# Softmax denominators in spare value columns, and a rank table stacked over 128 rows

## The chip, the cores and the metric

The kernel runs on one core of one Trainium2 chip. The metric is the device time of one execution in microseconds (us); the time before is the median of three runs. The engines are called PE (TensorE, matmuls; PEld is its weight loads), VectorE (DVE in the rows), ACT (ScalarE), GpSimd (POOL) and SP (SyncE, which issues most DMAs).

## What is computed

The reference is two transformer layers over x of shape (16, 256, 128): 16 sequences of 256 tokens, 16 heads of 8 dimensions.

```python
# layer 0
xn = _layernorm(x)
x = x + attn0(xn) + moe0(xn)          # attn0: causal, scores clipped to -10..10; moe0: one expert per token
# layer 1
xn = _layernorm(x)
x = x + attn1(xn) + moe1(xn)

def attn1(x, ...):                    # 38 offsets: 0..32, 48, 64, 96, 128, 192
    scores = einsum('bhnd,bhond->bhno', q, K_all) * scale + pos_bias     # invalid offsets: -inf
    out = einsum('bhno,bhond->bhnd', softmax(scores), V_all)
    gate = sigmoid(x @ Wgate.T + bgate)
    return flat(out) * gate @ Wout.T + bout
```

`moe1` sends each token to its two best of eight experts (128 to 512 to 128, exact Gelu) and adds a shared expert.

## The kernel before, in words

The whole program is written by hand, one instruction list for each engine, with semaphores between them; no planner orders anything, and each engine runs its list in order. `NS` = 8 steps per layer, two sequences (`n` = 2s and 2s+1) per step. `P` = 128, `T` = 256, `BLK` = 64, `PAIRS` = 8 pairs of heads, `VW` = 32, `DK` = 8.

**Attention of one sequence.** Scores stand transposed, keys on the rows: a pair of heads fills 128 rows, head 0 in rows 0 to 63 and head 1 in 64 to 127. The causal blocks of all pairs are packed into five units of 128x1024 (`UNITS`). Layer 0: `score` (L1518, PE), `exps` (L1256, ACT), `clip` (L668, VectorE), `weigh` (L1527, PE). Layer 1: `score1` (L1710, PE), `add_bias` (L914, VectorE, adds `key_table`, the bias by offset with -1e30 where there is none), `exps1` (L1363, ACT), `weigh`.

**`weigh` and `finish`.** `weigh(n, k)`, k = 0, 1, 2, multiplies the unit's exponentials by a stationary 128x32 f32 block. For `part` 0 it is `vals`, the values of one pair, which sit in columns 0 to 15 or 16 to 31 by the pair's parity, zeros elsewhere; for `part` 1 it is `ones_pad`, ones in the same places, which gives the softmax denominator, repeated over the 8 dimensions of its head. Both parities add into the same 32 rows of `psN[u]` (u = n mod 2): columns 0 to 255 are the numerators, 256 to 511 the denominators. Four groups of 32 columns stand beside each other in the array. `finish(u, n)` (L679, VectorE) then divides. Layer 0: a reciprocal of 128x256 (L689) and a product (L693). Layer 1: denominators times 1 + exp(-gate) (L684), reciprocal (L687), product. `eg` holds exp(-gate), which `gate_out` (L1348) computes on ACT. `out_project` (L1554, PE) multiplies by the output weights `wT1[:, 3]`, and `add_out` (L695, VectorE) adds to x. `weigh(n, 0)` waits for `heads_done` of sequence n-2, since `psN` has two buffers.

**The maxima of layer 1.** Before the scores of a sequence, `rank(m, i)` (L1721, PE) computes the same scores with queries on the rows (L1742, bf16, 64x64 tiles, one for each head) and adds the bias by offset with identity matmuls (L1748, and L1751 for unit 4). The bias table is split into two bf16 parts, `query_parts[:, k]`, k = 0, 1, each 128 rows x 8 pairs x 256; stationary is the 128x128 `ident16`, so there are two matmuls for each cell. `maxima` (L932, VectorE, L936) reduces each half unit, `negate` (L939) makes the negative maxima, `turn_maxima` (L1755, PE) turns them, `maxima_out` (L1354, ACT) and `load_maxima` (L320, DMA) put them as three more rows under the queries (51 rows at L1512). On VectorE `finish` of the previous sequence stands between `add_bias(n, 1)` and `maxima(m, 3)`.

**The tables.** GpSimd makes the query table in step 1 of layer 0 (`split_tables`, L500): it waits for the DMAs of `load_table` (L328, SP; head 0 to rows 0 to 63, head 1 to 64 to 127), reverses the key table, and makes part 0, the rest and part 1 of the query table. `table_step` counts its four operations; `rank(0, 0)` waits for 4. Behind it on GpSimd stands `scatter0` (L512), 32 indirect DMAs that send layer 0's tokens to their experts, which waits for VectorE's `slots0` (L795 to 810).

**At the start** GpSimd clears `vals` (L478) and VectorE fills `ones_pad` (L704 to 710).

## Time and profile before

| | us |
|---|---|
| median of three runs (1043.74 to 1049.31) | 1048.02 |
| the profiled execution | 1051.18 |
| its span, first to last instruction | 1049.4 |
| stage: start and layer 0 before its attention | 0 to 47 |
| stage: layer 0 attention, up to the scatter of tokens | 47 to 159 |
| stage: scatter, then layer 0 experts beside the last attention steps | 159 to 290 |
| stage: gather, projections and first maxima of layer 1 | 290 to 362 |
| stage: layer 1 attention | 362 to 782 |
| stage: layer 1 experts and sums | 782 to 1049 |

The profile is one execution taken by the hardware profiler. Busy time of an engine in a stretch says how full it is; the chain of waits is the work that ended last, followed back from the end, and says whose time sets the end. L12 is line 12 of the kernel, a shape is partitions x elements, and matmul forms such as 128*32 are rows times columns of the array. PEclk is the granted TensorE clock, 1.00 being 2.4 GHz and 0.50 being 1.2 GHz.

### The profile page before, as it was taken

How to read it: one execution, taken by the hardware profiler on the slowest of the kernel's cores; microseconds unless marked ns; L12 is line 12 of the kernel's file. 1: busy time of each engine (PE TensorE's matmuls, PEld its weight loads, DVE VectorE, ACT ScalarE, POOL GpSimd, SP SyncE). 2: the span in 40 equal slices, each digit the busy share in tenths (PEclk: the TensorE clock that was granted, in tenths of full speed). 3: DMA queues.
4: the chain of work that ended last, by engine and by line, in shares of the span. 5: the costliest groups of instructions: out<-in, count | busy, mean ns of one | idle time of the engine just before them, and what ended most of it. 6: DMA issues, size and time to landing. Idle time of an engine off the chain costs nothing.

```text
span 1049.4 us, 26009 instructions
## 1 busy us (share of the span) xinstructions
PE 824.4 (79%) x10514; PEld 602.2 (57%) x10514; DVE 596.1 (57%) x1360; ACT 355.5 (34%) x589; POOL 308.5 (29%) x315
## 2 busy tenths in 40 slices
PE   3575978738874788888988888989868999999980
PEld 1354856526642465555755555666647888887650
DVE  3488588817662677777657777777642222221432
ACT  3553244514532133243222322232233333333320
POOL 5235017833164131301010102777000000002775
PEclk8588698969985788898978888888879999999995
DMA  6967455657118424424230606241013666663222
GB/s 184 200 152 175 101 111 117 144 115 182 54 42 179 84 72 86 121 54 131 48 76 3 122 3 109 73 115 56 7 48 101 199 189 188 195 193 102 73 81 72
DMA packets 101794, 114.21 MB, mean 109 GB/s; under 512 B 12019, under 2 KB 88288, under 8 KB 98528
## 3 DMA queue, kind: packets, MB, share of 16 engines
q1 hardware_dynamic: 94272, 96.01, 38.4%
q0 software_dynamic: 7424, 16.79, 5.5%
q8 instruction: 74, 1.21, 0.5%
q14 instruction: 24, 0.20, 0.1%
HBM read 71.43 MB, written 46.18 MB: 112 GB/s over the span
## 4 chain that ended last, share of the span: by engine, by line
PE 46%; DVE 18%; POOL 13%; issue 10%; DMA 6%; ACT 4%; SPq 4%; DVEq 0%; POOLq 0%; ACTq 0%
PE psN L1549 10%; POOL tables L619 6%; PE psS L1512 5%; PE psS L1748 5%; PE psN L1933 4%; PE psS L1742 4%; DMA tables<-in_L_ffn_w 4%; POOL x_slots L519 3%; DVE wide_all L928 3%; DVE rden L687 3%; PE psA L1482 2%; PE psS L1923 2%; ACT XN L1210 2%; DVE granules L936 2%; PE psA L1461 2%
## 5 line engine op out<-in xcount | busy, mean ns | idle before, releaser
L1366 ACT ACTIVATE wide_all<-wide_all 128x1024 f32<-128x1024 f32 x80 | 84.5, 1057 | 230.4 <-DVE wide_all L928 211.2
L1549 PE MATMUL psN<-wide_all,vals 128*32 128x192 f32 (+3 forms) x2048 | 134.3, 337 | 12.9 <-DVE wide_all L677 4.9
L936 DVE TENSOR_REDUCE granules<-psS 128x8 f32<-128x512 f32 x160 | 106.2, 685 | 62.9 <-PE psS L1748 60.5
L677 DVE SCALAR_TENSOR_TENSOR wide_all<-wide_all,cap 128x1024 f32<-128x1024 f32 x80 | 101.0, 1278 | 63.9 <-ACT wide_all L1261 62.1
L1512 PE MATMUL psS<-qs,ks 48*64 48x256 bf16 (+7 forms) x2048 | 111.0, 249 | 30.2 <-DVE wide_all L928 19.0
L619 POOL DMA_INDIRECT tables<-y_slots,slots_at x64 | 61.2, 956 | 247.5 <-DMA y_slots<-tables 228.3
L1512 PEld LDWEIGHTS psS<-qs,ks 48*64 48x64 bf16 (+1 forms) x2048 | 89.9, 114 | 68.5 <-issue 27.9
L1549 PE MATMUL psN<-wide_all,ones_pad 128*32 128x192 f32 (+3 forms) x2048 | 125.3, 327 | 0.0
L1742 PE MATMUL psS<-ks,qs 48*64 48x128 bf16 (+3 forms) x1024 | 68.8, 247 | 43.4 <-DVE granules L936 36.8
L1261 ACT ACTIVATE wide_all<-psS 128x1024 f32<-128x1024 f32 x80 | 81.2, 1024 | 63.1 <-PE psS L1512 62.9
L1431 ACT ACTIVATE wide_all<-psS,tables 128x256 f32<-128x256 f32 x160 | 62.9, 475 | 105.2 <-PE psS L1923 56.2
L928 DVE TENSOR_TENSOR wide_all<-psS,tables 128x512 f32<-128x512 f32 (+2 forms) x192 | 86.2, 504 | 19.4 <-PE psS L1512 19.4
L486 POOL CAST q_parts<-q_rest 128x512 bf16<-128x512 f32 x16 | 9.9, 622 | 279.3 <-DVE q_rest L663 213.2
L1549 PEld LDWEIGHTS psN<-wide_all,vals 128*32 128x32 f32 x2048 | 60.2, 118 | 43.3 <-issue 12.1
L1748 PE MATMUL psS<-tables,ident 128*128 128x256 bf16 (+2 forms) x768 | 82.0, 245 | 1.9 <-issue 1.9
L1742 PEld LDWEIGHTS psS<-ks,qs 48*64 48x64 bf16 x1024 | 42.5, 111 | 68.3 <-DVE granules L936 41.9
L1549 PEld LDWEIGHTS psN<-wide_all,ones_pad 128*32 128x32 f32 x2048 | 65.6, 121 | 25.1 <-issue 10.6
L1933 PE MATMUL psN<-tables,wide_all 128*128 128x128 f32 x640 | 79.4, 277 | 0.0
L1923 PE MATMUL psS<-tables 128*128 128x256 f32 x320 | 75.6, 380 | 0.9 <-DVE tables L1121 0.9
L1933 PEld LDWEIGHTS psN<-tables,wide_all 128*128 128x128 f32 x640 | 74.5, 192 | 1.3
L596 POOL DMA_INDIRECT x_slots<-XN,slots_at x64 | 61.7, 965 | 19.4 <-issue 19.4
L1748 PEld LDWEIGHTS psS<-tables,ident 128*128 128x128 bf16 x768 | 55.4, 100 | 18.2 <-issue 3.3
(245 smaller groups left out, 1167.3 us busy)
## 6 DMA issues: line engine op xcount, KB each, us to landing
tables<-in_L_ffn_w SPq DMA_DIRECT2D x80, 256.0 KB, 3.0
qs<-scr_q SPq DMA_DIRECT2D x32, 384.0 KB, 6.4
ks<-scr_k SPq DMA_DIRECT2D x32, 384.0 KB, 9.7
scr_q<-q_parts SPq DMA_DIRECT2D x32, 192.0 KB
scr_k<-k_parts SPq DMA_DIRECT2D x32, 192.0 KB
tables<-x_slots SPq DMA_DIRECT2D x40, 128.0 KB, 2.2
y_slots<-tables SPq DMA_DIRECT2D x40, 128.0 KB, 2.9
scr_q<-q_parts SPq DMA_DIRECT2D x32, 128.0 KB
```

What stands on the lines that cost most here:

```text
L619: pool.indirect_dma_start(picked[:, t, k, :], None, y_slots, bass.IndirectOffsetOnAxis(ap=slots_at[:, k, t:t + 1], axis=0))\
L677: dve.scalar_tensor_tensor(out=to, in0=to, scalar=CLIP_LO, in1=top, op0=ALU.max, op1=ALU.min).then_inc(clipped, 1)
L928: last = dve.tensor_tensor(to[:, :, at:at + width], psS[1][:, :, at:at + width], key_table[:, p0:p0 + 3:2, 0:width], ALU.add)
L936: dve.tensor_reduce(out=granules[:, 16 * i + 8 * w:16 * i + 8 * (w + 1)], in_=psS[0][:, w, :].rearrange("p (g c) -> p g c", c=BLK), axis=A ...
L1261: act.activation(probs[i].rearrange("p (a c) -> p a c", a=2), psS[(UNITS * n + i) % 2][:], ACT.Exp, scale=SCALE).then_inc(exp_done, 1)
L1366: act.activation(probs[i], probs[i], ACT.Exp).then_inc(exp_done, 1)
L1512: last = pe.matmul(ps[r:r + BLK, w, at:at + width], kb[r:r + rows, p, t0 + BLK * b:t0 + BLK * (b + 1)], qb[r:r + rows, p, t0 + BLK * b:t0 ...
L1549: last = pe.matmul(psN[u][VW * g:VW * (g + 1), to:to + width], stationary, probs[i][:, from_:from_ + width], start=(k == 0 and b == 0 and ...
L1742: pe.matmul(psS[0][r:r + BLK, w, at:at + width], qb[r:r + HROWS, p, t0 + BLK * b:t0 + BLK * (b + 1)], kb[r:r + HROWS, p, t0:t0 + width], s ...
L1748: last = pe.matmul(psS[0][:, w, at:at + width], ident16[:], query_parts[:, k, p, T - width:T], start=False, stop=True, skip_group_check=True)
L1923: pe.matmul(psS[u][:, c // 2, c % 2 * SLOTS:(c % 2 + 1) * SLOTS], block_bufs["w1", u][:, c * P:(c + 1) * P], block_bufs["xT", u], start=Tr ...
L1933: last = pe.matmul(psN[u][:, t * D:(t + 1) * D], wide[u][:, c * SLOTS + t * P:c * SLOTS + (t + 1) * P], block_bufs["w2", u][:, c * D:(c + ...
```

## The change

1. `ones_pad` and all its matmuls go. `vals` holds the pair's values in columns 0 to 15 for every pair, and ones in column 16 (rows of head 0) and 17 (rows of head 1). Each parity of pairs has its own half of `psN`: columns 0 to 255 for even pairs, 256 to 511 for odd ones; of each 32 rows 16 are numerators, two are denominators, 14 are zero.
2. `finish` turns `psN` by 32x32 blocks into `heads_T`, so that tokens stand on the rows, takes the reciprocal of the 32 denominators of a row, multiplies in two products with the reciprocal repeated 8 times, and turns the result back. In layer 1 the gate is applied behind that, as (tanh(g/2) + 1) times the heads; the output weights are halved, and ACT computes Tanh in place of Exp. `weigh` now waits for the first transpose of sequence n-2.
3. `query_parts[:, h2]` holds both parts of head h2, part 0 in rows 0 to 63 and part 1 in rows 64 to 127. Stationary is `two_ident`, 128x64, two identities one above the other; a matmul adds both parts of one head and writes 64 rows. GpSimd makes head 0's table in step 1 and head 1's in step 2, with one more load of the table between, and `rank(0, 0)` waits for `table_step` 7.

```diff
             def load_table(to, a, heads_at, done):
-                for h2 in range(2):
-                    sp.dma_start(to[BLK * h2:BLK * (h2 + 1)],
+                for u, h2 in enumerate(heads_at):
+                    sp.dma_start(to[BLK * u:BLK * (u + 1)],
...
-                    load_table(turned_key, 0, key_table_in)
-                    load_table(turned_query, 1, query_table_in)
+                    load_table(turned_key, 0, (0, 1), key_table_in)
+                    load_table(turned_query, 1, (0, 0), query_table_in)
...
+                if s == 1:
+                    sp.wait_ge(table_step, 4)
+                    load_table(turned_query, 1, (1, 1), query_table_in)
...
             for u in range(VB):
-                last = pool.memset(vals[u][:], 0.0)
+                pool.memset(vals[u][:, :, :, 0:2 * DK], 0.0)
+                pool.memset(vals[u][:, :, :, 2 * DK + 2:VW], 0.0)
...
+            def split_query_table(h2):
+                pool.wait_ge(query_table_in, 32 * (h2 + 1))
+                pool.wait_ge(table_step, 3 * h2 + 1)
+                pool.tensor_copy(query_parts[:, h2], backward(turned_query)).then_inc(table_step, 1)
+                pool.wait_ge(table_step, 3 * h2 + 2)
+                pool.tensor_tensor(turned_query, turned_query, backward(query_parts[:, h2]), ALU.subtract).then_inc(table_step, 1)
+                pool.wait_ge(table_step, 3 * h2 + 3)
+                pool.tensor_copy(query_parts[BLK:P, h2], backward(turned_query[BLK:P])).then_inc(table_step, 1)
+                pool.wait_ge(table_step, 3 * h2 + 4)
...
                 if s == 1:
-                    split_tables()
+                    split_key_table()
+                    split_query_table(0)
+                if s == 2:
+                    split_query_table(1)
...
             def finish(u, n):
                 dve.wait_ge(weighed, 3 * n + 3)
+                dve.transpose(heads_T[:].rearrange("p a q r -> p (a q r)"), psN[u][:]).then_inc(heads_turned, 1)
+                dve.wait_ge(heads_turned, n + 1)
+                dve.reciprocal(rden[:], heads_T[:, :, :, 2 * DK:2 * DK + 2].rearrange("p a q h -> p q a h")).then_inc(rden_done, 1)
+                dve.wait_ge(rden_done, n + 1)
+                for a in range(2):
+                    dve.tensor_tensor(divided[:, :, a], heads_T[:, a, :, 0:2 * DK].rearrange("p q (h d) -> p q h d", d=DK),
+                                      bass.AP(tensor=rden[:].tensor, offset=rden[:, :, a, :].offset,
+                                              ap=[[T // 8, P], [4, T // 32], [1, 2], [0, DK]]), ALU.mult).then_inc(divided_done, 1)
+                dve.wait_ge(divided_done, 2 * n + 2)
+                turned = divided[:].rearrange("p q a h d -> p (q a h d)")
                 if layer[0]:
+                    dve.transpose(ungated, turned).then_inc(ungated_done, 1)
+                    dve.wait_ge(ungated_done, n + 1 - B)
                     dve.wait_ge(eg_out, n // 2 - NS + 1)
-                    dve.scalar_tensor_tensor(out=rden[:], in0=eg[n // 2 % 3][:, u * T:(u + 1) * T], scalar=1.0,
-                                             in1=psN[u][:, T:2 * T], op0=ALU.add, op1=ALU.mult).then_inc(gated, 1)
-                    dve.wait_ge(gated, n - B + 1)
-                    dve.reciprocal(rden[:], rden[:]).then_inc(rden_done, 1)
+                    dve.wait_ge(out_ps, n)
+                    dve.scalar_tensor_tensor(out=heads[:], in0=eg[n // 2 % 3][:, u * T:(u + 1) * T], scalar=1.0, in1=ungated,
+                                             op0=ALU.add, op1=ALU.mult).then_inc(heads_done, 1)
                 else:
-                    dve.reciprocal(rden[:], psN[u][:, T:2 * T]).then_inc(rden_done, 1)
-                dve.wait_ge(rden_done, n + 1)
-                if n:
-                    dve.wait_ge(out_ps, n)
-                dve.tensor_tensor(heads[:], psN[u][:, 0:T], rden[:], ALU.mult).then_inc(heads_done, 1)
+                    if n:
+                        dve.wait_ge(out_ps, n)
+                    dve.transpose(heads[:], turned).then_inc(heads_done, 1)
...
-            dve.memset(ones_pad[:], 0.0).then_inc(ones_done, 1)
...
+            for u in range(VB):
                 for h2 in range(2):
+                    rows = slice(BLK * h2, BLK * (h2 + 1))
+                    for h in range(2):
+                        dve.memset(vals[u][rows, :, :, 2 * DK + h:2 * DK + h + 1], float(h == h2))
+            dve.wait_ge(masks_done, 1)
+            for h2 in range(2):
+                rows = slice(BLK * h2, BLK * (h2 + 1))
+                dve.tensor_copy(two_ident[rows, :], ident[rows, rows])
...
-                act.activation(eg[step % 3][:], psA[:], ACT.Exp, scale=-1.0, bias=bqkg[:, 2:3]).then_inc(eg_out, 1)
+                act.activation(eg[step % 3][:], psA[:], ACT.Tanh, scale=0.5, bias=bqkg[:, 2:3]).then_inc(eg_out, 1)
...
                     if n >= 2:
-                        pe.wait_ge(heads_done, n - 1)
+                        pe.wait_ge(heads_turned, n - 1)
                 if k < 2:
-                    cells = [(b, at, [(k + 2 * g, 2 * k + g // 2, g % 2) for g in range(4)]) for b, at in PAIR_BLOCKS]
+                    cells = [(b, at, k, [(k + 2 * g, 2 * k + g // 2, g % 2) for g in range(4)]) for b, at in PAIR_BLOCKS]
                 else:
-                    cells = [(2, None, [(2 * g + j, 4, j) for g in range(4)]) for j in range(2)]
-                for b, at, group in cells:
+                    cells = [(2, None, j, [(2 * g + j, 4, j) for g in range(4)]) for j in range(2)]
+                for b, at, a, group in cells:
                     width = T - BLK * b
-                    for part in range(2):
-                        to = part * T + BLK * b
...
+                    to = a * T + BLK * b
+                    for g, (p, i, w) in enumerate(group):
+                        from_ = w * 2 * T + (p // 2 * P if at is None else at)
+                        last = pe.matmul(psN[u][VW * g:VW * (g + 1), to:to + width], vals[n % VB][:, b, p, :],
+                                         probs[i][:, from_:from_ + width], start=(k == 0 and b == 0), stop=(k == 2),
+                                         skip_group_check=True)
...
-                    pe.wait_ge(table_step, 4)
+                    pe.wait_ge(table_step, 7)
...
+                    if i < 4:
+                        for p, b, at in cells:
+                            width = BLK * (b + 1)
+                            for h2 in range(2):
+                                last = pe.matmul(psS[0][BLK * h2:BLK * (h2 + 1), w, at:at + width], two_ident[:],
+                                                 query_parts[:, h2, p, T - width:T], start=False, stop=True, skip_group_check=True)
+                    else:
+                        for h2 in range(2):
+                            last = pe.matmul(psS[0][BLK * h2:BLK * (h2 + 1), w, :], two_ident[:],
+                                             query_parts[:, h2, w:PAIRS:2, P:T], start=False, stop=True, skip_group_check=True)
```

## Rows read from the trace of the kernel before

**Rows 1.** Busy time by stretch, layer 1 attention; after each engine its instructions, then clock and DMA.

```profile
core 0: us, PE busy (x) PEld busy (x) DVE busy (x) ACT busy (x) POOL busy (x), PEclk, DMA share, GB/s
362.00:782.00 420.00, 353.39 (x5267) 246.03 (x5268) 302.19 (x720) 128.25 (x170) 99.49 (x105) 0.86 0.30 70
```

**Rows 2.** Chain by line: 47-139, 139-226, 226-290, 290-362, 362-782 us.

```profile
by line: PE psN L1549 21.0%; PE psA L1482 12.0%; PE psS L1512 11.6%; DVE wide_all L677 10.1%; ACT wide_all L1261 5.5%; DVE bias_f L846 4.5%; PE psA L1461 4.0%; issue 3.5%; PE psB L1462 2.8%; ACT XN L1210 2.7%; PE psA L1455 2.4%; PE psA L155
...
by line: POOL x_slots L519 40.2%; issue 32.8%; DMA x_slots<-XN,slots_at 7.8%; POOL q_parts L488 4.6%; DMA tables<-x_slots 3.9%; POOL k_parts L488 3.6%; POOL k_parts L486 3.6%; DVE wide_all L677 2.2%; POOL q_parts L486 1.6%; DVE routes L760 
...
by line: PE psN L1549 19.6%; PE psN L1617 12.8%; issue 11.8%; DVE rden L689 11.1%; PE psS L1512 8.2%; DVE tables L820 8.0%; ACT wide_all L1261 6.5%; DMA tables<-x_slots 5.4%; DMA y_slots<-tables 4.2%; PE psB L1609 3.2%; PE psA L1609 3.1%; D
...
by line: POOL acc L545 14.5%; issue 13.3%; PE psS L1748 10.0%; PE psS L1742 7.2%; ACT XN L1210 6.9%; PE psA L1461 5.8%; PE psB L1462 4.7%; POOL rstd L472 4.6%; PE psA L1455 4.6%; PE psA L1780 4.3%; DMA y_slots<-tables 3.8%; DVE X L829 3.2%;
...
by line: PE psN L1549 18.4%; PE psS L1748 10.2%; PE psS L1512 8.9%; PE psS L1742 8.1%; DVE wide_all L928 7.3%; DVE rden L687 6.7%; issue 4.0%; DVE granules L936 4.0%; PE psS L1751 3.5%; PE psB L1558 2.2%; PE psA L1482 2.1%; PE psA L1558 1.8
```

**Rows 3.** Chain, one period of layer 1: start us, us, what.

```profile
424.35 1.76 DVE rden L687
...
426.14 0.42 DVE heads L693
...
429.06 0.97 PE psS L1751 x2
...
434.97 3.34 PE psN L1549 x48
...
439.31 0.55 PE psS L1748 x6
439.86 0.34 PE psS L1742 x6
...
440.75 1.87 PE psN L1549 x48
...
444.95 1.01 PE psN L1549 x32
...
448.38 1.34 DVE wide_all L928 x3
```

**Rows 4.** Busy time by stretch around the same finish; columns as in rows 1.

```profile
423.50:427.20 3.70, 0.00 (x0) 0.00 (x0) 3.63 (x6) 0.26 (x1) 3.36 (x4) 1.00 0.72 192
427.20:437.40 10.20, 10.19 (x100) 6.11 (x104) 8.94 (x37) 3.13 (x6) 4.92 (x5) 0.52 0.44 110
437.40:447.60 10.20, 10.20 (x212) 7.79 (x204) 5.98 (x11) 3.21 (x5) 0.00 (x0) 0.97 0.03 8
```

**Rows 5.** Groups by line and form: weight loads (count | busy us, mean ns | idle before).

```profile
L1748 PEld LDWEIGHTS psS<-tables,ident 128*128 128x128 bf16 x768 | 55.4, 100 | 18.2 <-issue 3.3
L1742 PEld LDWEIGHTS psS<-ks,qs 48*64 48x64 bf16 x1024 | 42.5, 111 | 68.3 <-DVE granules L936 41.9 <-issue 18.5
```

**Rows 6.** Groups by line and form on VectorE, four of different work per element.

```profile
L793 DVE RECIPROCAL rs<-rs 128x32 f32<-128x32 f32 x1 | 0.4, 353 | 0.0
L774 DVE TENSOR_TENSOR routes<-routes 128x128 f32<-128x128 f32 x1 | 0.3, 286 | 0.0
L684 DVE SCALAR_TENSOR_TENSOR rden<-eg,psN 128x256 f32<-128x256 f32 x16 | 6.6, 410 | 2.3 <-PE psN L1549 2.3
L936 DVE TENSOR_REDUCE granules<-psS 128x8 f32<-128x512 f32 x160 | 106.2, 685 | 62.9 <-PE psS L1748 60.5 <-PE psS L1751 2.1
```

**Rows 7.** Groups by line and form on GpSimd: clearing the values, the longest table operation.

```profile
L478 POOL MEMSET vals<- 128x1024 f32 x4 | 3.7, 967 | 2.7 <-ACT XN L1210 2.7
L508 POOL TENSOR_TENSOR tables<-tables 128x2048 f32<-128x2048 f32 x1 | 4.1, 4056 | 0.1
```

**Rows 8.** Instructions in order of time around the scatter's start; in brackets the idle before.

```profile
158.53 0.18 DVE L810 CAST slots_at<-rs 128x32 int32<-128x32 f32 x1
...
159.65 1.27 POOL L519 DMA_INDIRECT x_slots<-XN,slots_at  x1 [18.75 <-issue]
```

**Rows 9.** Busy time by stretch of line L1549 alone: PE, PEld, clock, DMA.

```profile
362.00:782.00 420.00, 96.44 (x2048) 60.90 (x2048) 0.86 0.30 70
```

**Rows 10.** Groups by line on ACT: the table load at the start.

```profile
L1194 ACT ACT_TABLE_LOAD x1 | 1.3, 1283 | 0.8 <-PEq L1974 0.8
```

55 lines of the change are left out of this document (16 added, 39 removed).

## The prediction, made before the change was run

> **What bounds the kernel now.** I read the stages first, then the chain of waits by stage, then one period of it piece by piece. The stages are the rows by stretch: the second layer's attention takes 420 us, 362 to 782, and there PE is busy 353 us and VectorE 302 us, so PE leads with VectorE close behind it [rows 1]. The last 267 us (expert blocks of the second layer) hold nothing that the change touches. By stage and line [rows 2]: in 362 to 782 the value product L1549 has 18.4% (77 us), the rank table L1748 10.2% (43 us) and L1751 3.5% (15 us); L1549 also has 21.0% of 47 to 139 (19 us) and 19.6% of 226 to 290 (12.5 us), and L1748 has 10.0% of 290 to 362 (7 us). Between 139 and 226 the chain is GpSimd's scatter (L519, 40.2%), which the change does not shorten.
>
> One period of the second layer [rows 3]: `finish` ends the previous sequence on VectorE (reciprocal 1.76 us, product 0.42 us), PE waits for the maxima that stand behind it, and then PE carries the chain for 20 us. The reader should see two things there. The denominators are half of each `weigh`, whose three parts take 3.34, 1.87 and 1.01 us. The rank table's two parts take 0.55 us per pair of heads where the scores of the same columns take 0.34 us. Around the same `finish` PE does nothing for 3.7 us, then works the next 10.2 us at a granted clock of 0.52 (1.2 GHz nearly throughout) and the 10.2 us after those at 0.97 [rows 4]. That is why the first `weigh` costs 3.34 us and the second, of the same shape, 1.87.
>
> **The change part by part.** *Denominators.* Every product with `ones_pad` goes; the products with `vals` keep their shape (128 rows, 32 columns, four beside each other). Of 32 x 64 products half are left, so each piece of L1549 on the chain halves: 77 / 2 = 38.6 us in 362 to 782, 19.3 / 2 = 9.7 in 47 to 139, 12.5 / 2 = 6.3 in 226 to 290 [rows 2]. Pieces off the chain give nothing.
>
> *Rank table.* There are as many products as before, but each fills half of the array's columns, and two halves can run beside each other, as the four quarters of L1549 do and as the two heads of L1742 do. The nearest row is L1742 itself: the same six widths (256, 192, 64, twice) take 0.34 us where L1748 takes 0.55 [rows 3], a saving of 0.38 of each piece. That is 0.38 x 43 = 16.3 and 0.38 x 15 = 5.6 us in 362 to 782, and 0.38 x 7.2 = 2.7 us before it [rows 2]. Bounds: 0 if the halves run one after the other, half of each piece (36 us in all) if the column count alone decides. I take the L1742 row because its shapes are the same. The weights still have to be loaded as often, and a load of 64 columns takes 111 ns where one of 128 takes 100 [rows 5]. The Trainium skill speaks against this part (TensorEngine Tiling (Array Packing), Restrictions and Gotchas): column tiling excludes fast weight load. The trace agrees so far as the half-width load is no cheaper. If all 832 loads were uncovered, 11 ns each would take 9 us back and the sum would be 1004 instead of 995; PE loads beside the running products, and I leave it out.
>
> *`finish`.* Before, layer 1 takes about 0.41 + 1.76 + 0.42 = 2.6 us and layer 0 2.2 us, without the first of the three [rows 3]. After, it is a chain of a transpose of 128x512 out of PSUM, a reciprocal of 32 elements, two products of 128 elements, a transpose of 128x256, and in layer 1 the gate's operation. The reciprocal of 128x32 is in the trace with 353 ns, a product of 128x128 with 286, the gate's form with 410 [rows 6]. The trace has no transpose. From below I take the pass over 128x512 of PSUM at 685 ns (L936) and the 0.42 us of 128x256; from above the reciprocal's own slope, (1753 - 353) / 224 = 6.25 ns per element, which gives 3.35 + 1.75 us. I take the lower pair, 1.1 us, because every other single pass in the trace goes at about one element a cycle, and the reciprocal alone does not. Layer 1 is then 0.69 + 0.35 + 0.54 + 0.42 + 0.41 and five gaps of 0.02 = 2.5 us, layer 0 2.1 us: 0.1 us better each, over 16 and 5 finishes on the chain some 2 us. A single page has a price: the Trainium skill (VectorE: DVE Perf Modes, The three transpose paths) gives 311 ns for a 128x128 transpose in bf16; at a cycle per element that is an estimated 0.71 and 0.44 us, and the sum by it would be the same within 1 us.
>
> *Waits.* `weigh` of sequence n waits for the first transpose of n-2 instead of its last operation, which is earlier. The gate's Tanh stands where Exp stood, and the halved output weights cost nothing per step.
>
> *GpSimd and SP.* `vals` is cleared in eight strided pieces instead of four of 967 ns [rows 7], at the start, where the chain passes over it: 0.3 us more by the length of the pieces, up to 4 us if short runs cost double. VectorE gets 13 more small operations there, at most 13 x 0.18 us by the small operations before the scatter [rows 8], beside GpSimd's clearing; I take 0.5 us in all. The second query table adds three operations to GpSimd in step 2, at most 4.06 us each [rows 7], so 12 us. The scatter behind them starts at 159.65, after VectorE's slots at 158.53, and GpSimd was idle for 18.75 us before it [rows 8]: covered. Without that cover the scatter and the expert stage behind it would be late by up to 12 us. SP waits for the fourth table step in step 1; behind that wait stand the two loads of the second table and the next step's `spread`. The step waited for is work that GpSimd already did in the same place, so I put it at nothing.
>
> **How much survives.** In the period of rows 3 the raw saving is 1.67 + 0.93 + 0.50 us of `weigh` and 8 rank pieces, 2 x 0.37 slow (0.38 of 0.97) and 6 x 0.21 fast: 5.1 us. Two things take part of it. First, 2.4 us of it lie in the slow 10.2 us behind `finish`; if that stretch stays as long, half comes back as later work at 1.2 GHz. Second, from the last score to the next `finish` VectorE has 7.8 us of work (six maxima of 0.64, which follow each other closely, two biases of 1.34 and one of 1.3 [rows 3, 6]) in 10.6 us, so of the remaining 2.7 us about 2.0 can be had. That leaves 3.2 of 5.1, or 0.63. The stage's 38.6 + 16.3 + 5.6 = 60.5 us become 38 us. The VectorE floor of 302 us [rows 1] is far below 420 - 38. For 47 to 139 I take 6 of 9.7 (ACT's exponentials follow closely), for 226 to 290 5 of 6.3, for 290 to 362 2 of 2.7 (the maxima are then next).
>
> Sum: 38 + 6 + 5 + 2 + 2 - 0.5 = 52.5 us. The profiled execution took 1051.2 us around its span of 1049.4, 0.3% above the median of 1048.0. From 1051.2 this gives 998.7, and 3 us less in the frame of the median: **995 us**.
>
> **The rivals.** *All of it counts* (the slow stretches shrink with the work, VectorE keeps up): 60.5 + 9.7 + 6.3 + 2.7 + 2 - 0.5 = 81 us, so 967. For it: PE is on the chain without a gap for 20 us. Against it: VectorE's 7.8 us of 10.6.
>
> *A transpose at two cycles per element*: 1.1 us more on each of 21 finishes, 23 us, so 1018. *At the reciprocal's slope* it is 4.0 us more, 84 us, so 1079; this turns slower where a pair of transposes passes 1.1 + 2.5 = 3.6 us. Against both: no single pass in the trace but the reciprocal goes so slowly.
>
> *The clock falls*, on the other side: PE has less to do between the same waits, and the slow stretch behind `finish` lasts until the next one. In 362 to 782 PE is busy 353 us at 0.86, or 304 us of full-speed work [rows 1]. Half of L1549's busy 96 us there [rows 9] and 0.38 of the rank pieces go, 70 us or 60 at full speed, and 244 are left. With the 67 us in which PE is idle, a granted clock of 0.77 gives my 382 us; 0.66 gives 435, the point from which the kernel is slower whatever layer 0 gains; at 0.5, with all idle time filled, the stage takes 488, and the kernel 995 + 106 = 1101. For it: 0.52 behind the 3.7 us gap. Against it: it has come back each time while PE was fed. The Trainium skill (TensorE: Matmul & The Clock Gate, HAM oscillation) says that gaps throw the clock to half and that steady work brings it back; the rows agree, and by that rule a thinner PE is at risk.
>
> *The rank halves run in turn* (that part does not do what it says): 14 of the 38 us and the 2 go, 1010. *Tanh needs another table than Exp*: 16 table loads of 1.28 us [rows 10] on ACT, 0 to 20.5 us, so up to 1016; the Trainium skill (ScalarE: Activation LUTs, Table sets) puts both in one set, and no run here shows it.
>
> **How the numbers follow.** Chances: forecast 0.60, all of it 0.13, two-cycle transposes 0.08, halves in turn 0.06, table loads 0.03, clock 0.06, reciprocal-like transposes 0.04. The range 960 to 1030 takes in all but the last two and some of their edges. A difference of 0.5%, 5 us, is about what a measurement of this kernel can tell from no change. Faster: the first five, 0.90; within it 0.02; slower 0.08, from the last two.
>
> **What would show it.** After the change L1549 should have no rows with `ones_pad` and its pieces on the chain should be near 1.7, 0.94 and 0.5 us; the rank pieces 0.34; the transposes 0.69 and 0.42; `finish` 2.5 us; the granted clock of the attention stage above 0.7; one table load before the Gelu. The prediction is wrong if the pieces shrink so and the stage does not, which would put VectorE or the clock in PE's place, or if a transpose takes over 1.8 us.

## The result, and the profile after the change

The changed kernel takes 1020.88 us, the median of four runs (1019.80 to 1024.12), against 1047.18 us for the kernel before beside it: a ratio of 0.9757, with a 95% interval of 0.9721 to 0.9793. Measured again beside two later experiments (e15 below) it takes 1020.36, a ratio of 0.9688 (0.9660 to 0.9716). The direction was forecast, and 1020.9 lies inside the range of 960 to 1030, but the gain is 26 to 33 us where 52 were forecast.

The span went from 1049.4 to 1018.1 us, so the two profiled executions are 31.3 us apart. By stage (each time is the first start of the line named, before and after):

| stage, up to | before | after | gain in the stage | forecast |
|---|---|---|---|---|
| first scatter of tokens (L519, after L531) | 159.65 | 158.81 | 0.8 | 5.5 to 6 |
| first expert load | 222.86 | 223.33 | -1.3 | 0 |
| last expert store | 288.37 | 285.34 | 3.5 | 5 |
| first bias of layer 1 (L928, after L954) | 363.95 | 358.07 | 2.9 | 2 |
| shared expert (L1900, after L1925) | 781.64 | 750.34 | 25.4 | 38 and most of the 2 of `finish` |
| end of the span | 1049.4 | 1018.1 | 0.0 | 0 |

Two stages hold what is missing: some 5 us ahead of the scatter, some 14 us in layer 1's attention. These are single executions, and where two kernels are alike their stages still differ by some us: the scatter of the kernel before started at 156.43 in another execution (e8 below, alike up to there).

The attention stage by stretch, columns as in [rows 1], first before, then after:

```profile
363.95:781.64 417.69, 351.08 (x5254) 244.80 (x5249) 301.50 (x719) 127.73 (x170) 99.49 (x105) 0.86 0.30 70
```

```profile
358.07:750.34 392.27, 312.26 (x4229) 214.46 (x4225) 302.56 (x767) 127.33 (x169) 99.99 (x105) 0.75 0.31 75
```

VectorE's busy time is the same. PE's fell by 39 us only, because its granted clock fell from 0.86 to 0.75. Busy time times clock is PE's work at full speed: 302 us before, 234 after. The rest of its busy time is what half clock costs, 49 and 78 us; what is left of the stage are PE's waits, 67 and 80 us. So 68 us of work went, and 29 of them came back as slower clock and 13 as waits: 68 - 29 - 13 leaves the 25 us.

The chain of the same stage by line, after (before: the last line of [rows 2]):

```profile
by line: DVE wide_all L954 14.0%; PE psS L1538 8.8%; issue 7.0%; DVE granules L962 6.3%; PE psN L1573 6.0%; PE psS L1766 5.9%; PE psS L1772 4.2%; DMA qs<-mT 3.4%; PE psA L1508 2.7%; PE psA L1805 2.3%; DVE divided L702 2.3%; DVE heads_T L697
```

PE led this list before, with 18.4% for the value product and 10.2% for the rank table. Now VectorE's bias (L954) leads with 14.0% in place of 7.3%, the value product (L1573) has 6.0% and the rank table (L1772) 4.2%. By engine, over the whole span, the page of the profile has for the chain, before and after:

```profile
PE 46%; DVE 18%; POOL 13%; issue 10%; DMA 6%; ACT 4%; SPq 4%; DVEq 0%; POOLq 0%; ACTq 0%
```

```profile
PE 36%; DVE 23%; POOL 13%; issue 9%; DMA 8%; ACT 6%; SPq 5%; POOLq 0%; DVEq 0%; ACTq 0%
```

Summed by engine, the chain of the attention stage alone had 269 us of PE and 122 of VectorE before, and has 171 and 157 after (160 and 171 in e15, the same kernel again). So 98 us left PE's part of the chain, and some 73 came back: 35 on VectorE, 13 on ACT, 11 in DMA transfers, the rest on SP's queue and in time in which an engine waited for nothing that the profile shows ("issue").

Pieces of the chain in one period, after, to lay beside [rows 3] (start us, us, what):

```profile
490.53 0.57 PE psS L1772 x6
...
496.36 1.84 PE psN L1573 x24
...
499.20 0.34 PE psS L1772 x6
499.54 0.34 PE psS L1766 x6
...
500.22 1.00 PE psN L1573 x24
...
516.89 1.01 PE psN L1573 x16
```

The prices were right: `weigh` pieces of 1.84 and 1.00 us in place of 3.34 and 1.87, rank pieces of 0.34 at full clock. At half clock they are 1.84 and 0.57 us.

The new `finish` on VectorE, groups by line and form (duration in ns: least, median, most; first and last start):

```profile
L697 DVE STREAM_TRANSPOSE heads_T<-psN x32: 697/704/718, 66.0 to 745.9; 128x512 f32<-128x512 f32 x32
...
L702 DVE TENSOR_TENSOR divided<-heads_T,rden x64: 281/291/812, 67.1 to 747.3; 128x128 f32<-128x128 f32 x64
...
L712 DVE SCALAR_TENSOR_TENSOR heads<-eg,heads_T x16: 424/426/857, 387.2 to 748.1; 128x256 f32<-128x256 f32 x16
L708 DVE STREAM_TRANSPOSE heads_T<-divided x16: 445/445/446, 386.7 to 747.6; 128x256 f32<-128x256 f32 x16
```

The transposes are steady at 0.70 and 0.445 us. The products and the gate are not: their most is two to three times their median.

### The profile page after: what moved, and what is told of

Same layout as the page of the kernel before. It is cut to its first block, busy times and chain, and to the rows that moved or that the text cites. A ratio compares the mean times of both kernels' runs of the same rounds, so it can differ in the third digit from the quotient of the medians.

```text
span 1018.1 us, 22019 instructions
## 1 busy us (share of the span) xinstructions
PE 762.2 (75%) x8466; PEld 551.3 (54%) x8466; DVE 601.5 (59%) x1469; ACT 355.2 (35%) x590; POOL 314.8 (31%) x322
## 4 chain that ended last, share of the span: by engine, by line
PE 36%; DVE 23%; POOL 13%; issue 9%; DMA 8%; ACT 6%; SPq 5%; POOLq 0%; DVEq 0%; ACTq 0%
POOL tables L634 6%; DVE wide_all L954 5%; PE psS L1538 5%; PE psN L1958 4%; PE psN L1573 4%; DMA tables<-in_L_ffn_w 4%; POOL x_slots L531 4%; PE psS L1766 3%; DVE granules L962 3%; ACT XN L1236 2%; PE psA L1508 2%; PE psS L1772 2%; PE psS L1948 2%; PE psA L1487 2%; DVE wide_all L692 2%
## 5 line engine op out<-in xcount | busy, mean ns | idle before, releaser
L1538 PE MATMUL psS<-qs,ks 48*64 48x256 bf16 (+7 forms) x2048 | 122.1, 265 | 34.4 <-DVE wide_all L954 19.1
L1538 PEld LDWEIGHTS psS<-qs,ks 48*64 48x64 bf16 (+1 forms) x2048 | 98.5, 124 | 78.2 <-issue 34.7
L962 DVE TENSOR_REDUCE granules<-psS 128x8 f32<-128x512 f32 x160 | 105.9, 684 | 36.8 <-PE psS L1772 35.5
L1573 PE MATMUL psN<-wide_all,vals 128*32 128x192 f32 (+3 forms) x2048 | 114.2, 364 | 12.2 <-DVE wide_all L692 8.2
L1766 PE MATMUL psS<-ks,qs 48*64 48x128 bf16 (+3 forms) x1024 | 77.0, 271 | 48.2 <-DVE granules L962 44.0
L954 DVE TENSOR_TENSOR wide_all<-psS,tables 128x512 f32<-128x512 f32 (+2 forms) x192 | 86.2, 503 | 27.5 <-PE psS L1538 27.3
L1573 PEld LDWEIGHTS psN<-wide_all,vals 128*32 128x32 f32 x2048 | 64.7, 129 | 50.0 <-issue 16.7
L1766 PEld LDWEIGHTS psS<-ks,qs 48*64 48x64 bf16 x1024 | 47.6, 124 | 72.4 <-DVE granules L962 41.3
L611 POOL DMA_INDIRECT x_slots<-XN,slots_at x64 | 61.9, 968 | 19.4 <-issue 19.4
L1948 PEld LDWEIGHTS psS<-tables 128*128 128x128 f32 x320 | 57.8, 190 | 7.4 <-DVE tables L1147 1.2
L1772 PE MATMUL psS<-tables,two_ident 128*64 128x256 bf16 (+2 forms) x768 | 58.6, 266 | 0.0
L1160 DVE COPY tables<-psN 128x256 f32<-128x256 f32 x40 | 17.0, 425 | 59.2 <-PE psN L1958 59.2
L531 POOL DMA_INDIRECT x_slots<-XN,slots_at x32 | 39.3, 1227 | 26.6 <-issue 26.6
```

The source lines that it names most:

```text
L531: pool.indirect_dma_start(x_slots, bass.IndirectOffsetOnAxis(ap=slots0_at[:, t:t + 1], axis=0), XN[:, t, :], None).then_inc(slots0_in, 16)
L954: last = dve.tensor_tensor(to[:, :, at:at + width], psS[1][:, :, at:at + width], key_table[:, p0:p0 + 3:2, 0:width], ALU.add)
L962: dve.tensor_reduce(out=granules[:, 16 * i + 8 * w:16 * i + 8 * (w + 1)], in_=psS[0][:, w, :].rearrange("p (g c) -> p g c", c=BLK), axis=A ...
L1538: last = pe.matmul(ps[r:r + BLK, w, at:at + width], kb[r:r + rows, p, t0 + BLK * b:t0 + BLK * (b + 1)], qb[r:r + rows, p, t0 + BLK * b:t0 ...
L1573: last = pe.matmul(psN[u][VW * g:VW * (g + 1), to:to + width], vals[n % VB][:, b, p, :], probs[i][:, from_:from_ + width], start=(k == 0 a ...
L1766: pe.matmul(psS[0][r:r + BLK, w, at:at + width], qb[r:r + HROWS, p, t0 + BLK * b:t0 + BLK * (b + 1)], kb[r:r + HROWS, p, t0:t0 + width], s ...
```

## The experiments

**The second query table in layer 0.** Here is what VectorE does ahead of the scatter after the change, and under it GpSimd (start us, us, line, operation):

```profile
131.69 0.42 DVE L785 TENSOR_TENSOR routes<-logit,rs 128x256 f32<-128x256 f32 x1
132.15 1.26 DVE L786 TENSOR_TENSOR routes<-routes,rank 128x256 f32<-128x256 f32 x1
133.44 0.42 DVE L787 TENSOR_REDUCE rs<-routes 128x32 f32<-128x256 f32 x1
133.90 1.54 DVE L788 TENSOR_TENSOR routes<-routes,rs 128x256 f32<-128x256 f32 x1
135.47 4.16 DVE L812 TENSOR_TENSOR routes<-logit,rs 128x256 f32<-128x256 f32 x1
139.66 2.80 DVE L692 SCALAR_TENSOR_TENSOR wide_all<-wide_all,cap 128x1024 f32<-128x1024 f32 x1
```

```profile
133.07 2.09 POOL L517 CAST tables<-tables 128x2048 bf16<-128x2048 f32 x1
135.24 4.11 POOL L519 TENSOR_TENSOR tables<-tables 128x2048 f32<-128x2048 f32 x1
139.42 1.97 POOL L521 CAST tables<-tables 64x2048 bf16<-64x2048 f32 x1
```

L785 and L812 have the same form, and take 0.42 and 4.16 us: L812 stands as long as GpSimd's subtraction runs. The first experiment moved the table.

```diff
+                if s == 1:
+                    sp.wait_ge(table_step, 4)
+                    load_table(turned_query, 1, (1, 1), query_table_in)
                 if s + 2 < NS:
                     load(s + 2)
...
                     split_query_table(0)
-                if s == 2:
                     split_query_table(1)
```

> The changed kernel with head 1's query table loaded before step 1's queries and keys, and split at the end of step 1 on GpSimd, ahead of the low parts of step 2, not behind them. Theory A (the second table slows VectorE's routing because both engines work at once): the routing operations in 130 to 142 us are short again (the slowest, now 4.17 us, below 1 us), the scatter starts 5 to 6 us earlier than the 158.8 us of the changed kernel, and the whole is 4 to 6 us shorter, about 1015. Rival (something else holds the scatter, so the place of the table does not matter): the scatter starts within 1.5 us of 158.8 and the time stays at 1021 within 2.

Measured: 1023.32 us, ratio 0.9712 (0.9664 to 0.9760). The scatter starts at 160.06: the routing is short again, but GpSimd now works at 108 to 118 us, and there two clips of VectorE (L691) take 7.57 us where they took 2.45, and PE's logits start 6 us later. By its numbers the rival is the nearer one (the scatter within 1.5 us of 158.8; the time, 1021 within 2, just missed), though not for its reason. The theory was too narrow: moving the table moves its price. So the next two took it off GpSimd. In e5 the two lines below go and nothing takes their place; in e6 they go too, the load stands as in e1, and VectorE does the same three operations while it waits for the logits.

```diff
-                if s == 2:
-                    split_query_table(1)
```

```diff
                 clip(n, 2)
...
+                if s == 2:
+                    second_table()
                 clip(n, 3)
```

> The changed kernel without GpSimd's three operations of the second query table; the load stays, and the ranks use head 0's table for both heads, so the output leaves out head 1's own bias in the maxima. The first experiment showed that moving these operations 25 us earlier only moved their price. Theory A (VectorE operations beside them take up to four times as long, wherever they stand): without them the scatter starts 5 to 7 us earlier than the 158.8 us of the changed kernel and the time is 5 to 7 us shorter, ratio to before 0.969 to 0.971. Rival (half clock in the logits product and the later step sets the scatter's start, not GpSimd): the scatter starts within 2 us of 158.8, ratio 0.974 to 0.978.

> The changed kernel with the second query table loaded ahead of step 1's queries and keys and its three operations on VectorE, in the 10 us in which VectorE waits for PE's logits (115 to 125 us), in place of GpSimd. Theory A: the three take some 6.4 us (128x2048 at about an element a cycle, twice, and 64 rows of the same), nothing else runs slower, and the scatter starts at 153 to 155: ratio to before 0.969 to 0.972. Rival (VectorE's wait is not free, the clips behind it come late): the scatter starts at 158 or later and the ratio stays at 0.975 or above.

Measured: e5 1013.57 us, 0.9659 (0.9618 to 0.9700); e6 1014.39, 0.9673 (0.9634 to 0.9713). The scatter starts at 153.3 and 152.9, 5.5 to 6 us earlier, as the first theory of both has it; the ratios are a little below both forecasts. The time alone doesn't settle it: against e15's ratio of 0.9688 the two gain 0.3 and 0.15%, inside the intervals. The traces do. In the eight of the changed kernel, e4, e7, e9, e10 and e13 to e15, which all make the second table on GpSimd in step 2, the scatter starts at 158.8 to 163.6; in the four without it there (e5, e6, e11, e12) at 151.7 to 153.5. The first bias of layer 1 starts at 358.1 to 361.7 in the five of the eight that are alike up to there (the changed kernel, e7, e10, e13, e15), and at 353.9 and 353.0 in e5 and e6: some 6 us, about as much as at the scatter. On VectorE the three operations take 4.7 us where GpSimd takes 8.2, and L812's twin (L810) is short:

```profile
115.41 1.22 DVE L886 CAST tables<-tables 128x2048 bf16<-128x2048 f32 x1
116.66 2.29 DVE L888 TENSOR_TENSOR tables<-tables 128x2048 f32<-128x2048 f32 x1
118.98 1.22 DVE L890 CAST tables<-tables 64x2048 bf16<-64x2048 f32 x1
...
135.05 0.42 DVE L810 TENSOR_TENSOR routes<-logit,rs 128x256 f32<-128x256 f32 x1
```

**One part alone.** e2 is the changed kernel with point 3 of the change taken back whole, e3 with points 1 and 2 taken back. The line of each that matters most:

```diff
-                                last = pe.matmul(psS[0][BLK * h2:BLK * (h2 + 1), w, at:at + width], two_ident[:],
+                                last = pe.matmul(psS[0][:, w, at:at + width], ident16[:], query_parts[:, k, p, T - width:T], start=False,
```

```diff
-                dve.transpose(heads_T[:].rearrange("p a q r -> p (a q r)"), psN[u][:]).then_inc(heads_turned, 1)
+                    dve.reciprocal(rden[:], psN[u][:, T:2 * T]).then_inc(rden_done, 1)
```

> Only the denominators part of the change; the rank table as before. Theory A (the clock gives back much of what thinner PE work saves, and the second query table costs layer 0 some 5 us): layer 0 is 8 to 10 us shorter up to the scatter, layer 1's attention 15 to 20 us shorter at a granted clock near 0.80, so the time is 1018 to 1024, as good as both parts together. Rival (the two parts add up in proportion to the work they remove, 0.7 of the 26 us for this part): 1029, and the scatter starts no earlier than with both parts.

> Only the rank part of the change; the denominators as before. Theory A: layer 0 is 4 to 6 us longer than before the change (second table beside the routing), layer 1's attention 8 to 10 us shorter at a granted clock of 0.80 to 0.83, so 1042 to 1045 in all. Rival (in proportion to the removed work, 0.3 of 26 us): 1039. Third possibility, the halves of the rank product do not run beside each other: rank pieces on the chain stay at 0.55 us and the time rises to 1050.

Measured: e2 1026.92 us, 0.9743 (0.9698 to 0.9788), which can't be told apart from both parts (0.9757, and 0.9688 in e15); theory A has that ratio, but not the stages: its profiled execution took 1036.0, so they are rough (scatter at 155.1, 4.5 us earlier than before where 8 to 10 were forecast, attention 404, clock 0.81). e3 1053.15, 0.9998 (0.9966 to 1.0030): the rank part alone gains nothing. Theory A and the rival both had a gain; the time is that of the third case, but not for its reason, since the halves do run beside each other (0.34 us a piece). Its attention stage is 8 us shorter (409.7 at a clock of 0.79), as theory A had it, but its scatter starts at 167.5, 8 us later, and the stage at 375.4, 11 us later. The second table's price of some 6 us is part of that; the rest is not explained.

**The clock.** Extra matmuls (128x128 by 512 columns into a `psN` that nobody needs at that time, results not used) at four waits of PE in a step of layer 1, issued by `feed(n, times)`: e4 in the changed kernel, e8 in the kernel before, e9 with more of them.

The diff is that of e4; in e9 the four numbers are 10, 16, 10 and 10.

```diff
+                    feed(n, 6)
                     turn(NS + 2 * at + 2)
...
                 score1(n, 2)
+                feed(n, 10)
                 rank(m + 1, 4)
...
+                    feed(n + 1, 6)
                     turn(NS + 2 * at + 3)
...
+                feed(n + 1, 5)
                 score1(n + 1, 3)
```

> The changed kernel with extra matmuls (128x128 by 512 columns, results not used) put where PE waits in layer 1's attention: 10 ahead of unit 4's ranks and 6 ahead of the turn of normalised rows in the first sequence of a step, 6 and 5 at the like places in the second. At full clock they take 5.7 us per step of the 9.5 us that PE now waits. Theory A (PE's waits throw the clock to half, and that half clock is what eats the gain): the granted clock of the attention stage rises from 0.75 to 0.85 or more, and the stage gets 8 to 15 us shorter although PE has more to do: 1006 to 1013. Rival B (VectorE and the waits behind finish set the pace; the clock follows): the clock rises but the time stays at 1021 within 4. Rival C (the clock does not hang on the waits): the clock stays below 0.78 and the time grows by 10 us or more, since the extra matmuls then take twice as long.

> The kernel before the change with the same extra matmuls (results not used) at the same four places of layer 1's attention. Theory A (the clock costs the kernel before less, since its own work feeds it: half clock costs 55 us of that stage there and 79 after the change): the granted clock rises from 0.86 to 0.90 or above, and the time moves by less than 6 us either way, so that with the clock held up in both the change is worth 35 to 45 us, near the forecast 53 less the layer-0 price. Rival (the extra matmuls help any kernel of this form alike): the time falls by 12 to 18 us as it did for the changed kernel, and the change stays worth 26.

> The changed kernel with more of the extra matmuls (results not used): 10, 16, 10 and 10 in place of 6, 10, 6 and 5. With the first numbers the granted clock of layer 1's attention rose from 0.74 to 0.86 and the stage lost 10 us. Theory A (with the clock back VectorE is next, so only about a third of what the clock gives back shortens the stage): the clock rises to 0.92 or more and the ratio to before stays between 0.957 and 0.965, that of the first numbers being 0.961. Rival (the clock is the whole of what is missing): the ratio falls below 0.950. Third: the extra matmuls no longer fit into the waits, and the ratio rises above 0.968.

Measured: e4 1011.12 us, 0.9613 (0.9567 to 0.9658): more work, less time, as theory A had it (the rivals had the time unchanged or longer). The attention stage of e4, e8 and e9, columns as in [rows 1]:

```profile
355.40:737.20 381.80, 315.00 (x4357) 209.71 (x4375) 301.72 (x767) 126.40 (x169) 99.75 (x105) 0.86 0.32 77
```

```profile
362.90:767.20 404.30, 355.43 (x5402) 241.99 (x5398) 301.36 (x719) 127.13 (x169) 99.41 (x105) 0.95 0.31 73
```

```profile
360.50:746.50 386.00, 327.12 (x4468) 212.72 (x4483) 302.22 (x767) 126.85 (x169) 99.70 (x105) 0.89 0.32 76
```

By the same sum, e4 has 271 us of work, 44 of half-clock cost and 67 of waits, against 234, 78 and 80. It got 34 us of clock back, paid 37 us of extra work for it, and its waits shrank by 13. e8 fell to 1036.71, 0.9878 (0.9832 to 0.9925): the kernel before gains nearly as much from the same matmuls, so theory A of e8 is wrong and its rival right. With the extra matmuls in both, the stage is 404.3 - 381.8 = 22.5 us shorter by the change, no more than the 25 without. But this pair raised both clocks and did not level them: e8 is at 0.95 with 18 us of half-clock cost, e4 at 0.86 with 44, so 26 of the 29 us between the two kernels still stand, and what the change would be worth at an equal clock is not shown. e9 took 1017.32, 0.9653 (0.9612 to 0.9695), just past its theory A: another 8 us of clock cost went, and the stage is 4 us longer than e4's. Part of that is the extra matmuls (L1842), which no longer fit into the waits; the chain of e9's stage has them with 6.9%, 27 us:

```profile
by line: DVE wide_all L954 15.2%; PE psS L1538 7.9%; DVE granules L962 7.8%; issue 7.5%; PE psN L1842 6.9%; PE psS L1766 5.7%; PE psN L1573 4.9%; PE psS L1772 4.6%; DMA qs<-mT 2.9%; PE psA L1508 2.7%; PE psA L1805 2.3%; DVE divided L702 2.2
```

So half clock has a price, and how much of the missing gain it explains these three runs don't show.

**The order on VectorE.** `split` (L678) makes the remainders of the next step's queries and keys, from which GpSimd makes their low parts. e7 (first diff) puts `finish` and `split` behind the fourth unit's maxima, e10 (second) `split` alone behind both.

```diff
                     add_bias(n + u, 1)
+                    if ranks:
+                        maxima(m, 3)
...
                         finish(1 - u, n + u - 1)
-                    if ranks:
-                        maxima(m, 3)
```

```diff
                     add_bias(n + u, 1)
-                    if u == 0 and s + 2 < 2 * NS:
-                        split(s + 2)
...
                         maxima(m, 3)
+                    if u == 0 and s + 2 < 2 * NS:
+                        split(s + 2)
```

> The changed kernel with finish (and the remainders that stand ahead of it) behind the fourth unit's maxima on VectorE in layer 1, not ahead of them. Theory A (PE's wait of 4.7 us behind finish throws the clock, and no work of PE needs finish so early): the wait ahead of unit 4's ranks falls below 1.5 us, the granted clock of the attention stage rises from 0.75 to about 0.80, and the stage loses 10 to 18 us: ratio 0.958 to 0.966. Rival (VectorE is the bound of the period): the same wait turns up ahead of the fourth score unit, which needs the bias behind finish; the clock stays and the ratio is 0.973 to 0.978.

> The changed kernel with the remainders of the next step (two VectorE operations of 0.66 us, which also start GpSimd's low parts) behind finish and the fourth unit's maxima in layer 1, not ahead of finish. In the changed kernel GpSimd's low parts run beside the products and the gate of every second finish and make it 0.9 us longer. Theory A (the wait of 4.7 us behind these finishes is on the path): that wait falls to about 2.4 us in six periods, finish is 2.9 us in all of them, and the stage loses 8 to 14 us: ratio 0.962 to 0.968. Rival (VectorE's total work between two finishes counts, not its order): the wait moves to the next bias, the ratio is 0.973 to 0.978.

Measured: e7 1023.46 us, 0.9737 (0.9690 to 0.9783), the rival, though the clock did not stay: it rose to 0.79 and the stage got longer all the same (396.8 us). The waits of PE by line in the attention stage, before the change, in the changed kernel, then in e7 (us in total, times, longest):

```profile
PE psS L1742 <- DVE granules L936: 36.8, 18, 3.7
PE psS L1512 <- DVE wide_all L928: 19.0, 9, 3.5
PE psA L1455 <- ACT XN L1210: 3.7, 5, 0.9
...
PE psS L1512 <- DMA qs<-mT: 1.1, 1, 1.1
```

```profile
PE psS L1766 <- DVE granules L962: 44.0, 15, 4.7
PE psS L1538 <- DVE wide_all L954: 19.1, 23, 3.9
PE psA L1481 <- ACT XN L1236: 8.5, 5, 1.7
PE psS L1538 <- DMA qs<-mT: 3.9, 6, 1.9
```

```profile
PE psS L1538 <- DVE wide_all L954: 65.9, 33, 6.2
...
PE psS L1766 <- DVE granules L962: 6.1, 3, 2.6
```

The wait for the maxima turned into a wait for the next bias, 63 us in sum before and 72 after. e10 took 1019.38, 0.9683 (0.9634 to 0.9731): between its two cases, with a stage of 392.1 us, as long as the changed kernel's, and in its trace the collision only moved on. `finish` is free of it, but now the four sums into x that come next (L855) take 3.35 us, where the changed kernel has 1.12.

**What a microsecond is worth.** e13 (first diff) takes work from VectorE alone, e14 (second) from PE alone, e15 is the changed kernel beside them.

```diff
                 dve.wait_ge(heads_turned, n + 1)
+                if layer[0]:
...
+                    dve.scalar_tensor_tensor(out=heads[:], in0=eg[n // 2 % 3][:, u * T:(u + 1) * T], scalar=1.0, in1=ungated,
+                                             op0=ALU.add, op1=ALU.mult).then_inc(heads_done, 1)
+                    return
```

```diff
-                                last = pe.matmul(psS[0][BLK * h2:BLK * (h2 + 1), w, at:at + width], two_ident[:],
-                                                 query_parts[:, h2, p, T - width:T], start=False, stop=True, skip_group_check=True)
...
-                            last = pe.matmul(psS[0][BLK * h2:BLK * (h2 + 1), w, :], two_ident[:],
-                                             query_parts[:, h2, w:PAIRS:2, P:T], start=False, stop=True, skip_group_check=True)
```

> The changed kernel with layer 1's finish cut to its first transpose and the gate; the reciprocal, the two products and the second transpose are left out, so the output leaves out the division by the denominators. That takes 0.35 + 0.57 + 0.45 us and three gaps, 1.45 us, from each of 16 finishes, and 0.5 us more from six beside GpSimd: 26 us of VectorE's work in line. Theory A (VectorE's work between a sequence's biases has come next behind PE, so it counts nearly in full): layer 1's attention gets 15 to 26 us shorter, ratio to before 0.951 to 0.962. Rival (PE and its clock still set the end): 8 us or less, ratio 0.968 or above.

> The changed kernel without the products of the rank table, so that the maxima leave out the bias by offset: some 45 us less of PE's work at full speed in layer 1's attention, nothing else changed. Theory A (a microsecond taken from PE is worth less the thinner PE gets: 25 of the first 62): the granted clock falls below 0.72 and the stage gets only 5 to 14 us shorter, ratio to before 0.961 to 0.971. Rival (PE's work counts as the forecast had it, 0.63): 28 us, ratio 0.949.

> The changed kernel itself beside the other two, on the same chip: a ratio of 0.972 to 0.979, as at first.

Measured: e15 1020.36 us, 0.9688 (0.9660 to 0.9716), below its forecast; e13 999.35, 0.9488 (0.9454 to 0.9521); e14 1006.80, 0.9563 (0.9536 to 0.9590). The stage of e15, e13 and e14:

```profile
359.20:750.90 391.70, 306.75 (x4228) 211.07 (x4224) 302.26 (x767) 127.05 (x170) 99.87 (x105) 0.77 0.31 75
```

```profile
361.00:729.80 368.80, 301.17 (x4228) 207.80 (x4225) 280.75 (x703) 126.86 (x169) 100.13 (x105) 0.79 0.34 79
```

```profile
355.50:734.40 378.90, 261.08 (x3474) 183.72 (x3469) 299.82 (x767) 126.09 (x169) 99.70 (x105) 0.70 0.32 77
```

VectorE's busy time fell by 21.5 us, with its gaps by some 25, and the stage by 22.9: nearly all of it counts. PE's full-speed work fell by 236 - 183 = 53 us, and the stage by 12.8, a quarter of it; PE's waits rose from 85 to 118 us. Both ratios lie below the ranges of theory A, which were counted from 0.9757; counted from e15 the two are 21.0 and 13.6 us shorter, which is theory A of both (15 to 26, 5 to 14) and not the rivals (8 or less, 28). So after the change a microsecond of VectorE at `finish`, ahead of the maxima that PE waits for, counts about four times as much as one of PE's rank products. It isn't shown for VectorE's work elsewhere in the stage, nor that `finish` counted less before the change: no run took it out of that kernel, whose PE waited 36.8 us in the same place.

**Both together.** e11 is e6 with the extra matmuls of e4 (both diffs as above); e12 is e11 with the order of e10 and this:

```diff
-                feed(n, 10)
+                feed(n, 8)
```

> The changed kernel with the second query table on VectorE as in the sixth experiment and the extra matmuls of the fourth. If the layer-0 price and the clock price are two separate things, they add: 0.9757 less 0.0084 less 0.0144 gives a ratio of 0.953, within 0.949 to 0.957. If they are one thing (a shift of the clock windows by another start of the stage), the ratio stays near 0.961.

> As the one before, with the remainders behind finish and the fourth maxima, and 8 extra matmuls in place of 10 in the shorter wait. If the order on VectorE is worth 10 us by itself and adds to the rest: a ratio of 0.942 to 0.947. If VectorE's total work is the bound: 0.950 to 0.957.

Measured: e11 1005.82 us, 0.9546 (0.9507 to 0.9585), as if the two add (the other case had 0.961), and it is faster than both kernels. e12 took 1019.44, 0.9686 (0.9638 to 0.9733), worse than either case allowed. Its PE waits 31.3 us for the bias where e11's waits 20.7, and 11.0 us for the load of the maxima in place of 3.7. Of the 13 us between their profiled executions 4.7 lie ahead of the first bias of layer 1 (350.5 and 355.2), where the two kernels are alike, so the attention stage shows 9 (386.3 and 395.5). Why the order that did no harm in e10 costs that here is not settled.

## Why the prediction was wrong

**What held.** No products with `ones_pad` are left; the pieces of L1549 halved (1.84 for 3.34, 1.00 for 1.87 us); the rank halves run beside each other at the 0.34 us taken from L1742 [rows 3], so the part does what it says; the transposes cost 0.70 and 0.445 us for the forecast 0.69 and 0.42. Tanh loads no table more: ACT has the same two loads of 1283 ns. The part of the program behind the attention of layer 1 is 267.8 us long in both kernels. PE's work in the stage fell by 68 us at full speed, where the rival on the clock had 60. That 1020.9 lies in the range is no merit: the range takes in rivals at 1010, 1016 and 1018 (halves in turn, table loads, slow transposes), and none of those three came about.

**What failed first: "covered" on GpSimd.** The forecast looked at GpSimd's 18.75 idle us ahead of the scatter [rows 8] and put the three operations at nothing. They did fit into GpSimd's own idle time. What they slowed was VectorE, whose routing stands ahead of the same scatter. e5 and e6 show the price, 5.5 to 6 us at the scatter, and some 6 at the start of layer 1's attention; in the time of these two it is 6 to 7 us against either measurement of the changed kernel, and 2 to 10 by the ratios. It could be read in the trace of before: the line of 47 to 139 in [rows 2] names the bias operation L846 with 4.5%, a 3x128 operation that took 4.17 us, and GpSimd's subtraction beside it took 4.06 [rows 7]:

```profile
97.64 4.17 DVE L846 SCALAR_TENSOR_TENSOR bias_f<-bias_b,ident,bias_f 3x128 f32<-3x128 bf16 x1
```

```profile
97.61 4.06 POOL L508 TENSOR_TENSOR tables<-tables 128x2048 f32<-128x2048 f32 x1
```

The Trainium skill has the rule (SBUF — State Buffer, Who interferes with whom): a VectorE instruction with two inputs in SBUF contends with a GpSimd instruction that reads SBUF, one with at most one such input, outside its two-port modes, doesn't. It spoke against this change, and the prediction did not weigh it. The trace agrees: the products of two SBUF tiles took 0.28 us alone and up to 0.81 beside GpSimd, the transposes 0.70 and 0.445 always.

**What failed second: the price of `finish`.** 2.5 us were forecast, and alone it takes 2.56 (436.30 to 438.86). But five finishes of layer 1 and two of layer 0 stand where GpSimd makes the low parts of the next step, and there the one of layer 1 takes 3.47:

```profile
465.56 0.35 DVE L699 RECIPROCAL rden<-heads_T 128x32 f32<-128x32 f32 x1
465.94 0.97 DVE L702 TENSOR_TENSOR divided<-heads_T,rden 128x128 f32<-128x128 f32 x2
466.95 0.45 DVE L708 STREAM_TRANSPOSE heads_T<-divided 128x256 f32<-128x256 f32 x1
467.43 0.86 DVE L712 SCALAR_TENSOR_TENSOR heads<-eg,heads_T 128x256 f32<-128x256 f32 x1
```

```profile
465.00 1.15 POOL L496 TENSOR_TENSOR q_parts<-q_rest,q_parts 128x512 bf16<-128x512 f32 x1
466.10 0.67 POOL L494 CAST k_parts<-k_rest 128x512 bf16<-128x512 f32 x1
466.85 1.15 POOL L496 TENSOR_TENSOR k_parts<-k_rest,k_parts 128x512 bf16<-128x512 f32 x1
```

Before, the gate and the product took one input from PSUM and were steady beside the same GpSimd work (0.41 and 0.42 us). The change gave `finish` operations with both inputs in SBUF. PE's wait behind these finishes went from 3.7 us [rows 4] to 4.7. In place of 2 us gained, `finish` lost about 0.9 in each of seven places.

**What failed most: the factor 0.63.** The mechanism was the one named, the size was not. Of the 62 us of the stage (38.6 + 16.3 + 5.6, and 1.6 of `finish`) 25.4 survived, 0.41. The forecast gave back 1.9 of the 5.1 us of a period: half of the 2.4 that lie in the slow stretch, and 0.7 for VectorE. Over the stage's 60.5 us that is 14 us for the clock and 8 for waits. Measured, 68 us of work went, half clock took back 29 and PE's waits 13.

The rival on the clock named 0.77, but as the clock that goes with the forecast's own 382 us; its slow cases were 0.66 and 0.5, and 0.75 was measured. It is the forecast's own allowance for the slow stretch that was too small, and the one for waits. By the lines above, PE waits 7 us more for the maxima, 5 more for ACT's normalised rows and 3 more for the load of the maxima. The sign that the prediction gave for being wrong, VectorE or the clock in PE's place, came about in part: the chain of the stage went from 269 us of PE and 122 of VectorE to 171 and 157.

The floor for VectorE was taken from its busy time, 302 of 420 us [rows 1], and that is the wrong measure. VectorE is still idle for 90 of the 392 us; the two engines wait for each other in turn, and what counts is the work of VectorE that stands between two pieces of PE. e13 (0.9 of what is taken away at `finish` counts) and e14 (0.24 of what is taken from PE) are in line with it, after the change. Two things stay open. e4 and e9 gave back 34 and 42 us of half clock, and the stage got 10 and 6 us shorter, but they paid for it with 37 and 57 us of extra matmuls, so they don't show what the clock alone is worth. And e8 and e4 leave the clocks of the two kernels nearly as far apart as they were (0.95 and 0.86). How the missing 14 us split between the clock and VectorE can't be told from these runs.

## What to carry to other kernels

Idle time of an engine covers an added operation only if no other engine is slowed beside it: look in the trace for a small VectorE operation that lasts exactly as long as a GpSimd operation next to it, and count which inputs of a new operation lie in SBUF. When two engines that wait for each other are busy 84 and 72% of a stage, the second one's busy time is no floor: ask which of its operations the first one waits for. Here, after the change, a microsecond taken from the first engine's rank products was worth a quarter, one taken from the second ahead of such a wait 0.9. Where a change makes TensorE's work thinner, sum its work at full speed, its half-clock cost and its waits as three terms, before and after.

## What the runs showed of the hardware that was not expected

Matmuls that nobody needs made both kernels faster, by 13 us before the change and 8 to 15 after (against e15's ratio, or the first), as they filled PE's waits and the granted clock rose from 0.86 to 0.95 and from 0.75 to 0.86. More of them (e9) did no better. VectorE's block transpose of 128x512 f32 out of PSUM takes 0.70 us, hardly more than the maxima over as many columns (0.685 [rows 6]). And one GpSimd operation can hold a VectorE operation for its whole length, 0.42 us turning into 4.16.
